# Three row tiles loaded whole and multiplied in two halves of their rows, at the end of a graph layer with layer norm

## The chip, the cores and the metric

One Trainium2 chip, one of its cores. The metric is the device time of one execution in microseconds (us). Kernels are compared by the median of their executions. A profiled execution also has a span, from the first to the last instruction that the profile shows; the execution's own time lies a little above it.

## The reference

```python
def _layernorm(x, axis=-1, eps=1e-05):
    m = jnp.mean(x, axis=axis, keepdims=True)
    v = jnp.var(x, axis=axis, keepdims=True)
    return (x - m) / jnp.sqrt(v + eps)

def reference(x, adj, W, b):          # x 8192 x 64, adj 8192 x 8192, W 64 x 64, all float32
    h = x @ W
    return _layernorm(x + (adj @ h + b), axis=-1)
```

`adj` is read once: 8192 x 8192 x 4 bytes, 268 MB. Everything else is small.

## The kernel before

**Tiles.** The 8192 rows of `adj` are taken in 64 tiles of 128 rows (numbers 0 to 63), and four tiles make one of 16 blocks (0 to 15, `LAST` is 15). A tile is laid over the 128 partitions so that a partition holds a quarter of a row, 2048 numbers. It arrives in four parts (`SPT`, 32 rows each), each one indirect DMA of GpSimd (POOL) into a ring of five tiles (`load_part`, L501). The slot of tile n is that of tile n - 5, so its loads wait until that tile has been multiplied (`done_with`).

**Turning.** VectorE (DVE) transposes each part in place in squares of 32 x 32 (`turn`, L459), and counts `part_turned`.

**Multiplying.** TensorE (PE) then takes 64 chunks. For chunk c the stationary operand is `h[:, c, :]` (128 x 64) and the moving one is 32 columns of each of the four parts, so 128 columns (`multiply`, L343). Even chunks add into partitions 0 to 63 of a PSUM bank, odd ones into 64 to 127, which are two groups of 64 columns of the array. In the profile a float32 product is two MATMUL and two LDWEIGHTS records, so a tile has 128 of each. Tiles 0 to 55 go in pairs of 256 columns (`multiply_pair`, L338), tiles 56 to 63 one by one. `add_x` (L351) adds the residual `x` in four records of 64 columns, all into partitions 0 to 63.

**After a tile.** ScalarE (ACT) moves the sums with the bias to `sum_t` (L289, `sum_left`). For blocks 0 to 14 ACT reorders them (`stage`), PE turns them to rows (`to_rows`, L358), ACT keeps the rows (`keep_rows`), DVE takes mean and variance (`row_stats`), POOL the root (`block_rstd`), DVE the shift (`row_shift`), ACT normalises (`normalise`) and SyncE (SP) stores. For block 15, the last, each tile goes alone: `tile_to_rows` (L364) on PE, `tile_moments` on DVE, the root on POOL, `tile_apply` on ACT (tiles 60 and 61) or on DVE (62 and 63), and a store each.

**The end.** Tiles 61 to 63 are cut into lots of columns: 61 and 62 into two of 1024, 63 into four of 512 (`LOTS`; a lot still is four DMAs, L562, into `piece` indices). DVE turns a 1024 lot in four instructions, the first three 512 lots in two, the last in four. PE starts on a lot when all of its rows are turned (`lot_turned`). Tile 60 is loaded whole, like the tiles ahead of it (`END` is 61).

**Order of the work.** Every engine runs its own list as written by hand, in order. On DVE `row_stats(13)` stands behind tile 60, `row_shift(13)` behind the first lot of tile 62, `row_stats(14)` and `tile_moments(0)` and `(1)` behind tile 62, `row_shift(14)` behind the first lot of tile 63, `tile_moments(2)` behind its third, and `tile_moments(3)` with the two `tile_apply` at the end. On POOL `block_rstd(13)` stands behind the loads of the first lot of tile 63, `block_rstd(14)` and the roots of the last four tiles behind all loads; a `drain` stands ahead of the third. SP holds the stores of blocks 7 to 14 back (eight DMAs of four blocks each, L192) until the last lot has landed (L202).

Of the kernel before, what the change touches and what calls it, by code (L numbers as in the profile page):

```python
# [5 lines left out]
def gnn_residual_layernorm(nc: bass.Bass, x: bass.AP, adj: bass.AP, w: bass.AP, bias: bass.AP, out: bass.AP):  # L6
# [18 lines left out]
    P = 128  # L25
    SQ = 32
# [30 lines left out]
    TURN = 1024  # L57
    POOLED = 2
    assert TPB == NQ and N == QUAD * NQ and (LAST - KEPT) % TOGETHER == 0
# [5 lines left out]
    with ctx:  # L65
# [25 lines left out]
        moments = sb("moments", [P, TPB, 2])  # L91
        rstd = sb("rstd", [P, 2, TPB])
        shift = sb("shift", [P, 2, TPB])
        eps = sb("eps", [P, TPB])
        minus_half = sb("minus_half", [P, TPB])
        var_eps = sb("var_eps", [P, 2, TPB])
# [4 lines left out]
        late_scaled = sb("late_scaled", [P, POOLED])  # L101
        late_shift = sb("late_shift", [P, POOLED])
        minus_one = sb("minus_one", [P, POOLED])
# [38 lines left out]
        late_scaled_ready = sem("late_scaled_ready")  # L142
        late_shift_ready = sem("late_shift_ready")
# [9 lines left out]
        normed = x_t[:, :, :, :].rearrange("k v a r -> k (v a r)").rearrange("k (b w) -> k b w", b=BLOCKS)  # L153

# [24 lines left out]

        def bank(n):  # L180

            return acc[BANKS[n // 2] if n < PAIRED else n % 2]
# [3 lines left out]
        @block.sync  # L186
        def _(sp):
            sp.dma_start(x_sb, x.rearrange("(p m) k -> p m k", m=XP)).then_inc(x_landed, 16)
            def store(b, blocks):
                sp.wait_ge(normed_ready, b + blocks)  # L190
                for j in range(TPB):
                    sp.dma_start(out_v[j][:, b:b + blocks],  # L192
                                 normed[j:P:TPB, b:b + blocks]).then_inc(stored, 16)

            for b in range(KEPT):
                store(b, 1)
# [11 lines left out]
            sp.wait_ge(stored, (KEPT + (LAST - KEPT) // TOGETHER) * TPB * 16)  # L208
            sp.wait_ge(last_stored, TPB * 16)

        @block.scalar
        def _(act):
# [42 lines left out]
            def tile_apply(t):  # L255
                act.wait_ge(late_shift_ready, t + 1)
                nc.scalar.activation(late_normed[:, t, :], late_ps[t][:, 0:F], ACT.Identity,
                                     bias=late_shift[:, t:t + 1], scale=late_rstd[:, t:t + 1]
                                     ).then_inc(late_applied, 1)
# [19 lines left out]
            for n in range(PAIRED, TILES):  # L279
                b, t = divmod(n, TPB)  # L280
                if n == PAIRED:
                    keep_rows(PAIRS - 2)
                elif n == PAIRED + 1:
                    keep_rows(PAIRS - 1)
                elif b == LAST and t == 1:
                    keep_rows(PAIRS)
                    keep_rows(PAIRS + 1)
                act.wait_ge(tile_done, n + 1)
                nc.scalar.activation(sum_t[:, b % 2, t * P:(t + 1) * P], bank(n)[:, 0:P], ACT.Identity,  # L289
                                     bias=bias_col[:, 0:1]).then_inc(sum_left, 1)  # L290
                if n == PAIRED:
                    stage(PAIRS - 1)
                elif t == TPB - 1 and b == LAST - 1:
                    stage(PAIRS)
                    normalise(LAST - 3)
                elif b == LAST and t == 0:
                    stage(PAIRS + 1)
                elif b == LAST and t == 1:
                    normalise(LAST - 2)
                    tile_apply(0)  # L300
                    normalise(LAST - 1)
                elif b == LAST and t == 2:
                    tile_apply(1)
# [4 lines left out]
        def _(pe):  # L308
# [37 lines left out]
            def add_x(sums, v, a):  # L346

                for e in range(2):
                    at = sums[0:F, :].rearrange("k (v e r) -> k e v r", e=2, r=SQ)[:, e]  # L350
                    nc.tensor.matmul(at, ident[:, e * F:(e + 1) * F], x_t[:, bass.ds(v, VPT), a, :],  # L351
                                     start=False, stop=False)
# [39 lines left out]
            for n in range(PAIRED, TILES):  # L392
# [3 lines left out]
                if n < END:  # L396
                    pe.wait_ge(part_turned, (n + 1) * SPT)
                    for chunk in range(CHUNKS):
                        last = multiply(n, chunk, ring[:, :, n % RING, chunk * SQ:(chunk + 1) * SQ])
                        if chunk == 1:  # L400
                            add_x(bank(n)[:, 0:P], n // NQ * VPT, n % NQ)
                        elif chunk == CHUNKS // 4 and b == LAST and t > 0:
                            tile_to_rows(t - 1)
                        elif chunk == CHUNKS // 2 and t < 2:
                            j = PAIRS - 2 + t + (HALF if b == LAST else 0)
                            pe.wait_ge(rows_left, j)
                            to_rows(j)
                else:
                    for k, at, width, lot in lots(n):
                        pe.wait_ge(lot_turned, lot_turns[n, k])  # L410
                        for c in range(width // SQ):
                            last = multiply(n, at // SQ + c, lot[:, :, c * SQ:(c + 1) * SQ])
                            if k == 0 and c == 1:
                                add_x(bank(n)[:, 0:P], n // NQ * VPT, n % NQ)
                            elif k == 0 and c == 8:
                                tile_to_rows(t - 1)
                            elif k == 0 and c == 24 and n == END:
                                pe.wait_ge(rows_left, PAIRS + 1)
                                to_rows(PAIRS + 1)
# [4 lines left out]
        def _(dve):  # L424
# [13 lines left out]
            def row_shift(b):  # L438
# [5 lines left out]
                nc.vector.scalar_tensor_tensor(shift[:, i, :], moments[:, :, 0], -1.0, rstd[:, i, :],  # L444
                                               ALU.mult, ALU.mult).then_inc(shift_ready, 1)

            def tile_moments(t):
# [3 lines left out]
                nc.vector.bn_aggr(late_moments[:, t, :], late_stats[:, t, :]).then_inc(late_moments_ready, 1)  # L451

            def tile_apply(t):
                dve.wait_ge(late_rstd_ready, t + 1)
# [6 lines left out]
            for n in range(END):  # L461
                b, t = divmod(n, TPB)
                for s in range(SPT):
                    dve.wait_ge(part_landed[n % RING][s], (n // RING + 1) * 16)
                    turn(ring[:, s, n % RING, :].rearrange("p (c r) -> p c r", r=SQ)).then_inc(part_turned, 1)
                if t == 0 and b >= 2:
                    row_stats(b - 2)
                elif t == 2 and b >= 2:
# [22 lines left out]
        def _(pool):  # L491
# [22 lines left out]
            pool.memset(minus_one[:, :], -1.0).then_inc(rest_zeroed, 1)  # L514
# [8 lines left out]
            def block_rstd(b):  # L523
                pool.wait_ge(moments_ready, b + 1)
                pool.tensor_tensor(var_eps[:, b % 2, :], moments[:, :, 1], eps[:, :],
                                   ALU.add).then_inc(var_eps_ready, 1)
                pool.wait_ge(var_eps_ready, b + 1)
                pool.tensor_tensor(rstd[:, b % 2, :], var_eps[:, b % 2, :], minus_half[:, :],  # L528
                                   ALU.pow).then_inc(rstd_ready, 1)

            for n in range(END):
# [8 lines left out]
                if n == RING - 1:  # L540

                    pool.wait_ge(consts_ready, 1)
                    pool.wait_ge(rest_zeroed, 3)
# [26 lines left out]
            for t in range(TPB):  # L570
                if t == POOLED:

                    pool.drain()
# [3 lines left out]
                pool.wait_ge(var_eps_ready, LAST + t + 1)  # L578
                pool.tensor_tensor(late_rstd[:, t:t + 1], late_var[:, t:t + 1], minus_half[:, t:t + 1],
                                   ALU.pow).then_inc(late_rstd_ready, 1)  # L580
                if t >= POOLED:

                    continue
                pool.wait_ge(late_rstd_ready, t + 1)
# [30 lines left out]
```

## Time and profile before

| | |
|---|---|
| median of 3 executions | 663.62 us (663.61 to 664.48) |
| profiled execution, its own time | 663.67 us |
| its span | 661.9 us |
| PE busy | 555.2 us (84%) |
| DVE busy | 602.5 us (91%) |
| POOL busy | 292.3 us (44%) |
| ACT busy | 75.8 us (11%) |
| bytes of `adj` moved | 268.45 MB, 97.7% of the 16 DMA engines' span |
| mean DMA rate | 413 GB/s |

A busy share is over the whole span, and the change touches only the last 60 us. So the views that matter are the chain of waits (what released each step, followed back from the end) and the timelines of single engines in that stretch. A row "A B ENGINE L343 ... xN [C <-X]" starts at A us, lasts B us, merges N instructions, and its engine had been idle for C us until X released it. PEclk is the granted clock of TensorE as a share of 2.4 GHz.

### The profile page before, as it was taken

The numbers are of one execution on the slowest core, as the hardware profiler recorded it, in microseconds if no ns is written. First come the engines' busy times: TensorE is split into PE (matmuls) and PEld (weight loads), VectorE is DVE, ScalarE is ACT, GpSimd is POOL, SyncE is SP. The second block draws the span as 40 slices with busy tenths as digits, with TensorE's granted clock in tenths as the row PEclk, the third lists the DMA queues.
The fourth block names the chain that finished last, engine by engine and source line by source line (L and its number), as shares of the span: only waits on it lengthen the run. The fifth ranks groups of instructions, "written<-read, shape, count | busy, mean of one in ns | idle before, by whom it ended". The sixth has DMA issues, their size and how long they took to land.

```text
span 661.9 us, 11726 instructions
## 1 busy us (share of the span) xinstructions
PE 555.2 (84%) x5184; PEld 420.9 (64%) x5184; DVE 602.5 (91%) x415; ACT 75.8 (11%) x205; POOL 292.3 (44%) x368
## 2 busy tenths in 40 slices
PE   4598788799788998879888888987978988899797
PEld 4588556476555665556666655755655665579797
DVE  2998999999999999999999999999999999999995
ACT  3400000001010010101001010010101001011111
POOL 7714432425433244441435423354352445337762
PEclk9898889989889988989988899897999888999899
DMA  8999999999999999999999999999999999999995
GB/s 335 423 421 420 421 421 419 421 419 421 423 420 422 423 421 421 422 423 421 422 422 422 421 423 423 421 422 421 423 420 422 422 421 421 422 422 418 411 401 182
DMA packets 42204, 273.07 MB, mean 413 GB/s; under 512 B 5824, under 2 KB 7744, under 8 KB 10816
## 3 DMA queue, kind: packets, MB, share of 16 engines
q0 software_dynamic: 38720, 268.45, 97.7%
q1 hardware_dynamic: 3072, 4.16, 1.8%
q8 instruction: 19, 0.31, 0.2%
q10 hardware_dynamic: 384, 0.07, 0.1%
q14 instruction: 9, 0.07, 0.0%
HBM read 270.57 MB, written 2.10 MB: 412 GB/s over the span
## 4 chain that ended last, share of the span: by engine, by line
PE 42%; DMA 39%; POOL 9%; DVE 5%; issue 4%; POOLq 0%; ACT 0%
DMA ring<-in_adj_dram,quarter 39%; PE acc L338 34%; POOL ring L501 9%; DVE ring L459 5%; PE acc L343 5%; PE acc L351 1%; PE rows_ps L358 1%; POOL quarter L494 0%; PE late_ps L364 0%; PE h_ps L364 0%; POOLq L65 0%; ACT sum_t L289 0%; DVE late_normed L455 0%; POOL ident L516 0%; DVE late_stats L449 0%
## 5 line engine op out<-in xcount | busy, mean ns | idle before, releaser
L459 DVE STREAM_TRANSPOSE ring<-ring 128x2048 f32<-128x2048 f32 (+1 forms) x270 | 588.5, 2192 | 51.6 <-DMA ring<-in_adj_dram,quarter 49.5
L338 PE MATMUL acc<-ring,h 128*64 128x256 f32 x3584 | 451.9, 403 | 88.7 <-DVE ring L459 88.7
L338 PEld LDWEIGHTS acc<-ring,h 128*64 128x64 f32 x3584 | 310.8, 145 | 202.7 <-DVE ring L459 95.1
L501 POOL DMA_INDIRECT ring<-in_adj_dram,quarter x244 | 230.9, 947 | 340.3 <-PE acc L338 274.3
L343 PE MATMUL acc<-ring,h 128*64 128x128 f32 x1024 | 61.5, 277 | 4.2 <-DVE ring L459 4.2
L343 PEld LDWEIGHTS acc<-ring,h 128*64 128x64 f32 x1024 | 58.7, 139 | 5.1 <-issue 4.7
L273 ACT ACTIVATE sum_t<-acc,bias_col 128x256 f32<-128x256 f32 x22 | 10.4, 474 | 246.2 <-PE acc L338 246.2
L562 POOL DMA_INDIRECT ring<-in_adj_dram,piece x32 | 30.5, 953 | 9.5 <-issue 9.5
L245 ACT COPY rows_sb<-rows_ps 128x128 f32<-128x128 f32 x30 | 8.0, 266 | 210.6 <-PE rows_ps L358 210.6
L351 PEld LDWEIGHTS acc<-x_t,ident 128*64 128x64 f32 x256 | 26.7, 176 | 6.9 <-issue 4.1
L351 PE MATMUL acc<-x_t,ident 128*64 (+1 forms) x256 | 27.0, 263 | 0.0
L358 PEld LDWEIGHTS rows_ps<-fold,half_sum 128*128 128x128 f32 x120 | 15.6, 190 | 10.7 <-issue 10.7
L251 ACT ACTIVATE x_t<-rows_sb,shift,rstd 128x64 f32<-128x64 f32 x60 | 21.5, 429 | 0.0
L358 PE MATMUL rows_ps<-fold,half_sum 128*128 128x64 f32 x120 | 19.7, 287 | 0.0
L235 ACT COPY half_sum<-sum_t 128x256 f32<-128x256 f32 x30 | 19.4, 648 | 1.2
L316 PE MATMUL acc<-ident,ring 128*64 128x128 f32 x128 | 9.6, 314 | 8.6 <-DMA ring<-in_x_dram 8.6
L528 POOL TENSOR_TENSOR rstd<-var_eps,minus_half 128x4 f32<-128x4 f32 x15 | 15.6, 1039 | 1.2
L316 PEld LDWEIGHTS acc<-ident,ring 128*64 128x64 f32 x128 | 8.6, 162 | 9.3 <-POOL fold L521 8.6
L269 ACT ACTIVATE sum_t<-acc,bias_col 128x128 f32<-128x128 f32 x12 | 3.8, 364 | 61.2 <-PE acc L338 61.2
L431 DVE BATCH_NORM_STATS2 stats<-rows_sb 128x6 f32<-128x64 f32 x60 | 8.4, 202 | 0.0
L326 PE MATMUL h_ps<-w,x_t 128*128 128x128 f32 x64 | 7.5, 278 | 1.0 <-ACT x_t L220 1.0
L326 PEld LDWEIGHTS h_ps<-w,x_t 128*128 128x128 f32 x64 | 7.4, 191 | 1.2 <-issue 1.2
(36 smaller groups left out, 44.5 us busy)
## 6 DMA issues: line engine op xcount, KB each, us to landing
ring<-in_adj_dram,quarter POOLq DMA_INDIRECT x244, 17.4
ring<-in_x_dram SPq DMA_DIRECT2D x1, 2048.0 KB, 7.8
out_dram<-x_t SPq DMA_DIRECT2D x8, 128.0 KB
out_dram<-x_t SPq DMA_DIRECT2D x28, 32.0 KB
ring<-in_adj_dram,piece POOLq DMA_INDIRECT x32, 21.6
out_dram<-late_normed SPq DMA_DIRECT2D x3, 32.0 KB, 2.6
w<-in_L_gnn_W_dram ACTq DMA_DIRECT2D x2, 16.0 KB, 7.1
out_dram<-late_normed ACTq DMA_DIRECT2D x1, 32.0 KB, 1.5
```

The source lines that it names most:

```text
L235: nc.scalar.copy(half_sum[:, :, :].rearrange("m t (q j) -> m t q j", j=TPB), sum_t[:, b % 2, :].rearrange("m (j q t) -> m t q j", j=TPB, t ...
L251: last = nc.scalar.activation(normed[:, b, t * F:(t + 1) * F], rows_sb[:, b % 2, t, :], ACT.Identity, bias=shift[:, b % 2, t:t + 1], scale ...
L316: last = nc.tensor.matmul(xt_ps[g % 2][e * F:(e + 1) * F, n * P:(n + 1) * P], x_sb[:, e * SQ + g * GROUP + n, :], ident[:, :], start=True, ...
L326: last = nc.tensor.matmul(h_ps[g % 2][:, n * 2 * F:(n + 1) * 2 * F], x_t[:, g * GROUP + n, :, :].rearrange("k a r -> k (a r)"), w2[:, :, : ...
L338: return nc.tensor.matmul(bank(2 * i)[e * F:(e + 1) * F, 0:2 * P], h[:, chunk, :], rows, start=(chunk < 2), stop=(chunk >= CHUNKS - 2))
L343: return nc.tensor.matmul(bank(n)[e * F:(e + 1) * F, 0:P], h[:, chunk, :], rows, start=(chunk < 2), stop=(chunk >= CHUNKS - 2))
L351: nc.tensor.matmul(at, ident[:, e * F:(e + 1) * F], x_t[:, bass.ds(v, VPT), a, :], start=False, stop=False)
L358: last = nc.tensor.matmul(rows_ps[:, t * F:(t + 1) * F], half_sum[:, t, :], fold[:, :], start=True, stop=True)
L459: return nc.vector.transpose(at, at)
L501: pool.indirect_dma_start(ring[:, s, n % RING, :], None, adj_quarters, bass.IndirectOffsetOnAxis(ap=quarter[:, j:j + 1], axis=0),).then_in ...
L528: pool.tensor_tensor(rstd[:, b % 2, :], var_eps[:, b % 2, :], minus_half[:, :], ALU.pow).then_inc(rstd_ready, 1)
L562: pool.indirect_dma_start(place[:, s, :], None, adj.rearrange("n (a w) -> (n a) w", w=width), bass.IndirectOffsetOnAxis(ap=piece[:, lot, s ...
```

## The change

Tiles 61 and 62 are loaded whole as well (`END` is 63 now), so only tile 63 is in lots, three of them: 1024, 512, 512. Tiles 60, 61 and 62 (`HALVED` to `END`) are multiplied in two halves of their rows: PE waits for parts 0 and 1, runs all 64 chunks on 64 columns, then waits for parts 2 and 3 and runs all 64 chunks again. `add_x` and the small products are spread over the halves. On POOL the root of block 14 also takes the variances of tiles 60 and 61, in one call over six columns, and what made their own roots and shifts is gone. ACT applies tiles 60 and 61 behind tile 62's sums, issues their stores, and issues the last two of the eight held stores.

```diff
-    LOTS = {TILES - 3: (1024, 1024), TILES - 2: (1024, 1024), TILES - 1: (512, 512, 512, 512)}
+    LOTS = {TILES - 1: (1024, 512, 512)}
     END = TILES - len(LOTS)
+    HALVED = TILES - TPB
+    PARTS = SPT // 2
...
+    WIDE = TPB + POOLED
+    ACT_STORES = 2
...
@@ sync
-            for t in range(POOLED):
-                sp.wait_ge(late_applied, t + 1)
-                sp.dma_start(out_tile[t], late_normed[:, t, :]).then_inc(last_stored, 16)
             for s in range(SPT):
                 sp.wait_ge(lot_landed[TILES - 1, len(LOTS[TILES - 1]) - 1][s], 16)
-            for b in range(KEPT, LAST, TOGETHER):
-                store(b, TOGETHER)
+            for b, j in kept[:len(kept) - ACT_STORES]:
+                sp.wait_ge(normed_ready, b + TOGETHER)
+                sp.dma_start(out_v[j][:, b:b + TOGETHER], normed[j:P:TPB, b:b + TOGETHER]).then_inc(stored, 16)
@@ scalar
                 elif b == LAST and t == 1:
                     normalise(LAST - 2)
-                    tile_apply(0)
+                elif b == LAST and t == 2:
                     normalise(LAST - 1)
-                elif b == LAST and t == 2:
-                    tile_apply(1)
+                    for late in range(POOLED):
+                        tile_apply(late)
+                    for late in range(POOLED):
+                        act.wait_ge(late_applied, late + 1)
+                        act.dma_start(out_tile[late], late_normed[:, late, :]).then_inc(last_stored, 16)
+                    for s in range(SPT):
+                        act.wait_ge(lot_landed[TILES - 1, len(LOTS[TILES - 1]) - 1][s], 16)
+                    for first, j in kept[len(kept) - ACT_STORES:]:
+                        act.wait_ge(normed_ready, first + TOGETHER)
+                        act.dma_start(out_v[j][:, first:first + TOGETHER],
+                                      normed[j:P:TPB, first:first + TOGETHER]).then_inc(stored, 16)
@@ tensor
+            def multiply_half(n, half, chunk):
+                e = chunk % 2
+                return nc.tensor.matmul(bank(n)[e * F:(e + 1) * F, half * P // 2:(half + 1) * P // 2], h[:, chunk, :],
+                                        ring[:, half * PARTS:(half + 1) * PARTS, n % RING, chunk * SQ:(chunk + 1) * SQ],
+                                        start=(chunk < 2), stop=(chunk >= CHUNKS - 2))
...
+                elif n < END:
+                    for half in range(2):
+                        pe.wait_ge(part_turned, n * SPT + (half + 1) * PARTS)
+                        for chunk in range(CHUNKS):
+                            last = multiply_half(n, half, chunk)
+                            if chunk == 1:
+                                add_x(bank(n)[:, half * P // 2:(half + 1) * P // 2], n // NQ * VPT + half, n % NQ, 1)
+                            elif half == 0 and chunk == 16 and t > 0:
+                                tile_to_rows(t - 1)
+                            elif half == 0 and chunk == 48 and t < HALF:
+                                pe.wait_ge(rows_left, PAIRS + t)
+                                to_rows(PAIRS + t)
@@ vector
+                    if n == END - 1 and s == PARTS - 1:
+                        row_shift(LAST - 2)
...
+            row_stats(LAST - 1)
+            tile_moments(0)
+            tile_moments(1)
             for n in LOTS:
...
-                    if (n, k) == (TILES - 2, 0):
-                        row_shift(LAST - 2)
-                    elif (n, k) == (TILES - 2, 1):
-                        row_stats(LAST - 1)
-                        tile_moments(0)
-                        tile_moments(1)
-                    elif (n, k) == (TILES - 1, 0):
+                    if (n, k) == (TILES - 1, 0):
                         row_shift(LAST - 1)
-                    elif (n, k) == (TILES - 1, 2):
+                    elif (n, k) == (TILES - 1, 1):
                         tile_moments(2)
@@ gpsimd
             def block_rstd(b):
+                cols = columns(b)
                 pool.wait_ge(moments_ready, b + 1)
+                if b == LAST - 1:
+                    pool.wait_ge(late_moments_ready, POOLED)
...
             block_rstd(LAST - 1)
-            for t in range(TPB):
-                if t == POOLED:
-                    pool.drain()
+            pool.drain()
+            for t in range(POOLED, TPB):
...
-                pool.tensor_tensor(late_scaled[:, t:t + 1], late_moments[:, t, 0:1], late_rstd[:, t:t + 1],
-                                   ALU.mult).then_inc(late_scaled_ready, 1)
-                pool.wait_ge(late_scaled_ready, t + 1)
-                pool.tensor_tensor(late_shift[:, t:t + 1], late_scaled[:, t:t + 1], minus_one[:, t:t + 1],
-                                   ALU.mult).then_inc(late_shift_ready, 1)
```

## Rows read from the trace of the kernel before

**Rows 1.** The page: busy time by engine, and granted clock in 40 slices

```profile
PE 555.2 (84%) x5184; PEld 420.9 (64%) x5184; DVE 602.5 (91%) x415; ACT 75.8 (11%) x205; POOL 292.3 (44%) x368
PEclk9898889989889988989988899897999888999899
```

**Rows 2.** Chain of waits from 590 us on: start us, us, what held the chain

```profile
598.13 22.87 DMA ring<-in_adj_dram,quarter
...
621.03 2.32 DVE ring L459
...
623.49 0.70 PE acc L343 x4
...
651.03 6.27 PE acc L343 x110
```

**Rows 3.** Timeline of DVE: whole parts, turned as they land

```profile
603.62 2.31 DVE L459 STREAM_TRANSPOSE ring<-ring 128x2048 f32<-128x2048 f32 x1
...
621.03 2.31 DVE L459 STREAM_TRANSPOSE ring<-ring 128x2048 f32<-128x2048 f32 x1 [0.20 <-DMA ring<-in_adj_dram,quarter]
```

**Rows 4.** Timeline of DVE from 623 us to the end

```profile
623.26 0.56 DVE L431 BATCH_NORM_STATS2 stats<-rows_sb 128x6 f32<-128x64 f32 x4
...
624.16 13.60 DVE L459 STREAM_TRANSPOSE ring<-ring 128x1024 f32<-128x1024 f32 x12
637.69 0.12 DVE L444 SCALAR_TENSOR_TENSOR shift<-moments,rstd 128x4 f32<-128x4 f32 x1
637.73 5.07 DVE L459 STREAM_TRANSPOSE ring<-ring 128x1024 f32<-128x1024 f32 x4
642.72 0.56 DVE L431 BATCH_NORM_STATS2 stats<-rows_sb 128x6 f32<-128x64 f32 x4
...
644.28 2.35 DVE L459 STREAM_TRANSPOSE ring<-ring 128x1024 f32<-128x1024 f32 x2
...
651.13 0.19 DVE L449 BATCH_NORM_STATS2 late_stats<-late_ps 128x6 f32<-128x64 f32 x1
...
651.46 2.46 DVE L459 STREAM_TRANSPOSE ring<-ring 128x512 f32<-128x512 f32 x4
```

**Rows 5.** Timeline of ACT: the sums of tiles 57, 58, 60, 61, 62, 63

```profile
604.87 0.37 ACT L289 ACTIVATE sum_t<-acc,bias_col 128x128 f32<-128x128 f32 x1 [3.32 <-PE acc L343]
611.89 0.37 ACT L289 ACTIVATE sum_t<-acc,bias_col 128x128 f32<-128x128 f32 x1 [6.66 <-PE acc L343]
...
633.38 0.37 ACT L289 ACTIVATE sum_t<-acc,bias_col 128x128 f32<-128x128 f32 x1 [9.96 <-PE acc L343]
...
641.86 0.37 ACT L289 ACTIVATE sum_t<-acc,bias_col 128x128 f32<-128x128 f32 x1 [4.19 <-PE acc L343]
...
649.59 0.37 ACT L289 ACTIVATE sum_t<-acc,bias_col 128x128 f32<-128x128 f32 x1 [1.40 <-PE acc L343]
...
657.33 0.37 ACT L289 ACTIVATE sum_t<-acc,bias_col 128x128 f32<-128x128 f32 x1 [7.07 <-PE acc L343]
```

**Rows 6.** Timeline of PE: 64 column products between 128 column ones

```profile
641.66 0.28 PE L351 MATMUL acc<-x_t,ident 128*64 128x64 f32 x2
641.77 0.27 PE L343 MATMUL acc<-ring,h 128*64 128x128 f32 x1
641.78 0.28 PE L351 MATMUL acc<-x_t,ident 128*64 128x64 f32 x2
```

**Rows 7.** Timeline of PE's weight loads in 637.23 to 637.31 us

```profile
637.24 0.20 PEld L343 LDWEIGHTS acc<-ring,h 128*64 128x64 f32 x4
```

**Rows 8.** Timeline of PE: idle gaps ahead of tiles

```profile
273.31 0.65 PE L338 MATMUL acc<-ring,h 128*64 128x256 f32 x4 [2.54 <-DVE ring L459]
...
613.52 0.44 PE L343 MATMUL acc<-ring,h 128*64 128x128 f32 x4 [1.68 <-DVE ring L459]
...
623.49 0.70 PE L343 MATMUL acc<-ring,h 128*64 128x128 f32 x4 [2.56 <-DVE ring L459]
```

**Rows 9.** Windows behind such gaps: us, busy us (records) by engine, PEclk, DMA share, GB/s

```profile
613.50:617.00 3.50, 3.48 (x65) 3.50 (x67) 3.29 (x2) 0.00 (x0) 2.58 (x4) 1.00 1.01 421
623.50:627.00 3.50, 3.50 (x38) 3.50 (x40) 3.46 (x10) 0.00 (x0) 2.92 (x4) 0.56 1.03 410
...
273.40:276.80 3.40, 3.40 (x37) 3.05 (x39) 3.20 (x2) 0.02 (x1) 2.65 (x3) 1.00 1.02 424
```

**Rows 10.** Timeline of POOL: last issue, and the root behind the drain

```profile
640.85 0.95 POOL L562 DMA_INDIRECT ring<-in_adj_dram,piece  x1 [0.30 <-issue]
...
644.05 1.04 POOL L528 TENSOR_TENSOR rstd<-var_eps,minus_half 128x4 f32<-128x4 f32 x1
...
656.26 0.19 POOL L576 TENSOR_TENSOR late_var<-late_moments,eps 128x1 f32<-128x1 f32 x1 [8.53 <-issue]
```

**Rows 11.** Timeline of SP: the stores behind the last landing

```profile
652.68 5.71 SPq L192 DMA_DIRECT2D out_dram<-x_t  x8
659.97 0.34 SPq L207 DMA_DIRECT2D out_dram<-late_normed  x1
```

More of the change, by code:

```diff
@@ L90, in gnn_residual_layernorm @@
         stats = sb("stats", [P, TPB, 6])
[L91 to L96, printed above, removed]
+        moments = sb("moments", [P, WIDE, 2])
+        rstd = sb("rstd", [P, 2, WIDE])
+        shift = sb("shift", [P, 2, WIDE])
+        eps = sb("eps", [P, WIDE])
+        minus_half = sb("minus_half", [P, WIDE])
+        var_eps = sb("var_eps", [P, 2, WIDE])
         late_stats = sb("late_stats", [P, TPB, 6])
@@ L153, in gnn_residual_layernorm @@
         normed = x_t[:, :, :, :].rearrange("k v a r -> k (v a r)").rearrange("k (b w) -> k b w", b=BLOCKS)
+        kept = [(b, j) for b in range(KEPT, LAST, TOGETHER) for j in range(TPB)]
         def lots(n):
@@ L178, in done_with, with columns @@
             return n // 2 * 2 + 2 if n < PAIRED else n + 1
+        def columns(b):
+            return WIDE if b == LAST - 1 else TPB
         def bank(n):
@@ L188, in _ @@
             sp.dma_start(x_sb, x.rearrange("(p m) k -> p m k", m=XP)).then_inc(x_landed, 16)
-            def store(b, blocks):
-                sp.wait_ge(normed_ready, b + blocks)
+            for b in range(KEPT):
+                sp.wait_ge(normed_ready, b + 1)
                 for j in range(TPB):
[L192 to L196, printed above, removed]
-            for t in range(POOLED):
-                sp.wait_ge(late_applied, t + 1)
-                sp.dma_start(out_tile[t], late_normed[:, t, :]).then_inc(last_stored, 16)
+                    sp.dma_start(out_v[j][:, b:b + 1], normed[j:P:TPB, b:b + 1]).then_inc(stored, 16)
             for s in range(SPT):
                 sp.wait_ge(lot_landed[TILES - 1, len(LOTS[TILES - 1]) - 1][s], 16)
-            for b in range(KEPT, LAST, TOGETHER):
-                store(b, TOGETHER)
+            for b, j in kept[:len(kept) - ACT_STORES]:
+                sp.wait_ge(normed_ready, b + TOGETHER)
+                sp.dma_start(out_v[j][:, b:b + TOGETHER], normed[j:P:TPB, b:b + TOGETHER]).then_inc(stored, 16)
             sp.wait_ge(late_normed_ready, TPB - POOLED)
             sp.dma_start(out_tile[TPB - 1], late_normed[:, TPB - 1, :]).then_inc(last_stored, 16)
-            sp.wait_ge(stored, (KEPT + (LAST - KEPT) // TOGETHER) * TPB * 16)
+            sp.wait_ge(stored, (KEPT * TPB + len(kept)) * 16)
             sp.wait_ge(last_stored, TPB * 16)
@@ L255, in tile_apply @@
             def tile_apply(t):
-                act.wait_ge(late_shift_ready, t + 1)
+                act.wait_ge(shift_ready, LAST)
+                i, at = (LAST - 1) % 2, TPB + t
                 nc.scalar.activation(late_normed[:, t, :], late_ps[t][:, 0:F], ACT.Identity,
-                                     bias=late_shift[:, t:t + 1], scale=late_rstd[:, t:t + 1]
+                                     bias=shift[:, i, at:at + 1], scale=rstd[:, i, at:at + 1]
                                      ).then_inc(late_applied, 1)
@@ L344, in multiply, with add_x @@
                                         start=(chunk < 2), stop=(chunk >= CHUNKS - 2))
-            def add_x(sums, v, a):
+            def multiply_half(n, half, chunk):
[3 more added lines that the diff above has]
+                                        start=(chunk < 2), stop=(chunk >= CHUNKS - 2))
+            def add_x(sums, v, a, count=VPT):
                 for e in range(2):
                     at = sums[0:F, :].rearrange("k (v e r) -> k e v r", e=2, r=SQ)[:, e]
-                    nc.tensor.matmul(at, ident[:, e * F:(e + 1) * F], x_t[:, bass.ds(v, VPT), a, :],
+                    nc.tensor.matmul(at, ident[:, e * F:(e + 1) * F], x_t[:, bass.ds(v, count), a, :],
                                      start=False, stop=False)
@@ L401, in _ @@
                             add_x(bank(n)[:, 0:P], n // NQ * VPT, n % NQ)
[L402 to L407, printed above, removed]
+                        elif chunk == CHUNKS // 2 and t < HALF:
+                            pe.wait_ge(rows_left, PAIRS - 2 + t)
+                            to_rows(PAIRS - 2 + t)
+                elif n < END:
[10 more added lines that the diff above has]
+                                to_rows(PAIRS + t)
                 else:
@@ L416, in _ @@
                                 tile_to_rows(t - 1)
-                            elif k == 0 and c == 24 and n == END:
-                                pe.wait_ge(rows_left, PAIRS + 1)
-                                to_rows(PAIRS + 1)
                 last.then_inc(tile_done, 1)
@@ L443, in row_shift @@
                     dve.wait_ge(normed_ready, b - 1)
-                nc.vector.scalar_tensor_tensor(shift[:, i, :], moments[:, :, 0], -1.0, rstd[:, i, :],
+                cols = columns(b)
+                nc.vector.scalar_tensor_tensor(shift[:, i, 0:cols], moments[:, 0:cols, 0], -1.0, rstd[:, i, 0:cols],
                                                ALU.mult, ALU.mult).then_inc(shift_ready, 1)
```

27 lines of the change are left out of this document (10 added, 17 removed).

## The prediction

> **What bounds the kernel now.** I read the page first, then the chain of waits, then each engine's timeline at the end. The page has DVE at 91% and PE at 84% [rows 1], but these are means over stages. Up to 621 us the chain is a load in flight [rows 2]: whole parts are turned the moment they land, eight of them from 603.62 to 621.03 us, so one per 17.41 / 7 = 2.487 us [rows 3], while a turn itself takes 2.23 us (621.03 to 623.26, the next instruction [rows 3, 4]). Loads set that pace. From 623.49 us the chain is PE alone up to 657.3 us [rows 2]: PE starts tile 60 late, since it waits for all four parts, and then never waits for data again. So the last 34 us are four tiles of PE work, 60 to 63. DVE runs beside it without a gap of note and ends its last turn at 651.46 + 2.46 = 653.92 us [rows 4], 3.4 us ahead of PE's end. Behind PE's end stand the last sums at 657.33 us [rows 5] and a tail to the end of the span at 661.9 us, 4.5 us.
>
> PE's prices come from the starts of ACT's sums, which follow the last product of a tile at once [rows 5]. Tile 58, plain: 611.89 - 604.87 = 7.02 us. Tile 62, with one `tile_to_rows`: 649.59 - 641.86 = 7.73, so that costs 0.71. Tile 61, with `to_rows` too: 641.86 - 633.38 = 8.48, so that costs 0.75. Tile 63 is 7.74.
>
> **What the change does to DVE.** The number of turned columns is the same. Tiles 61 and 62 go in 8 turns of 2048 instead of 16 of 1024; twelve of 1024 took 637.69 - 624.16 = 13.53 us, 1.13 each or 2.26 for 2048 columns [rows 4], against 2.23, which is nothing. What differs is how late the last one may start. Today the last four turns of tile 62 come 1.27 us apart (5.07 / 4, over the bare 1.13), so they follow the landings, and tile 62 is turned at 642.72 [rows 4]. With whole parts the last part of tile 62 is the eighth behind 621.03: it lands at about 621.03 + 8 x 2.487 = 640.93. DVE is free then (623.26 + 0.90 of statistics = 624.16, + 7 x 2.23 = 639.8). It is turned at 640.93 + 2.23 = 643.16, 0.44 us later than now; the coarser grain costs what the quicker landing gives, and a little more. Then the statistics of block 14 and of two late tiles as before, 644.28 - 642.72 = 1.56, to 644.72. From there to `tile_moments(2)` DVE had six turns and a shift in 651.13 - 644.28 = 6.85 us [rows 4]; the six are now four (lot of 1024) and two (first 512). The lot of 1024 is turned after four of them, at 644.72 + 6.85 - 2 x 1.13 = 649.3, and the very last turn ends at 653.92 + 0.44 = 654.4.
>
> **PE, tile by tile.** PE starts 0.15 us behind a turn's end (623.34 against 623.49 [rows 2, 3]). The unknown is the price p of a record of 64 columns. The bound from above is that it costs as much as one of 128, 7.02 / 128 = 55 ns, since each needs its own weight load and these are doubled in number. The bound from below is 7.02 / 256 = 27 ns. Nearest are the `add_x` records [rows 6]: two start at 641.66 and two at 641.78, so one per 60 ns or a little less in one group of columns, while the other group still started its 128 column product at 641.77. Two groups side by side would then give p = 29 to 30 ns. That needs weight loads for both groups at once: four started in 0.20 - 0.14 = 0.06 us [rows 7], two for each group. I take p = 29, so half a tile, 128 records and `add_x` beside them, is 3.8 us (3.9 with 0.1 for a half's `add_x`), and keep 27 and 55 as ends. What no row shows is whether PE can be fed at this rate for long: today a load and a product share 55 ns.
>
> PE leaves tile 59 at 620.93 (623.49 - 2.56 [rows 8]). Parts 0 and 1 of tile 60 are turned by then, so it goes on at once instead of waiting to 623.49: tile 60 is 2 x 3.9 + 0.75, to 629.5; tile 61, 2 x 3.9 + 0.75 + 0.71, to 638.8. The first half of tile 62 has its parts at 621.03 + 6 x 2.487 + 2.31 = 638.3, so it starts at 638.8 and ends at 643.4; the second half needs part 3, 643.24 + 0.15 = 643.4. It ends at about 647.3. Now PE is ahead of the data and waits for the 1024 lot: 649.35 + 0.15 = 649.5. **So the 2.5 us of idle that the halves remove at tile 60 come back as 2 us of idle ahead of tile 63**, and from 649.5 tile 63 costs 7.74 plus 0.27 for a product's way through an empty array (0.27 us is one record [rows 6]): sums at 657.5 against 657.33 [rows 5]. The last two lots don't bind: last turn 654.4 + 0.15, 32 products at 55 ns and 0.27 give 656.6.
>
> PE has 2.1 us in hand by this (649.5 - 647.4), over six halves of 128 records: p may be 29 + 2.1 / 0.768 = 32 ns before the end moves at all. Beyond, each ns costs 0.768 us.
>
> **What hides beside it.** POOL issues 12 loads fewer. The loads of tile 63's first lot wait for tile 58 (611.89 [rows 5]), and then POOL waits in `block_rstd(13)` for statistics at 624.16; queued behind are eight loads of the 512 lots, 1.25 us each, so they are issued by 636 instead of the last at 640.85 [rows 10]. They are to land at 646 to 652: hidden. If that cover went, each us late would be one. The roots of tiles 60 and 61 leave POOL's list; block 14's root over six columns instead of four costs perhaps 0.3 on 1.04 us [rows 10] and is wanted by `row_shift(14)` at 649.3, 3 us later. The `drain` starts about 1 us earlier, and its 8.53 us [rows 10] end ahead of 656; the last root is wanted at 658.9. `row_shift(13)` behind part 1 of tile 62 waits for nothing.
>
> ACT gains four DMA issues, two applies and two waits between the sums of 62 and 63, and whoever waits for the sums of 63 is the end itself. They start behind `row_shift(14)` at 649.35: 1.43 + 0.8 of activations, two stores at 0.35, two at 5.71 / 8 = 0.71 [rows 11], done at 653.7, 3.8 us ahead of the sums of 63. SP keeps six of the eight held stores, behind a landing that is no later; the last store (659.97 [rows 11]) never waited for them. All of this costs nothing.
>
> **The sum.** 657.33 becomes 657.5, the tail of 4.5 us stays: +0.2 on the profiled execution's 663.67 (661.9 of span and 1.8 around it, 0.05 above the median of 663.62): **663.9 us**.
>
> **Rivals.** (a) Half products don't come at half price. At p = 55 PE's four tiles grow by (55 - 32) x 0.768 = 17.7 us: 681.6. At 41, a load and 64 columns one after the other in each group, half of 55 + 27: +6.9, 670.8. For it speaks that no row shows loads and products at twice today's rate for more than a few records; against it [rows 6] and [rows 7]. It decides from 32 ns on. In the Trainium skill, "TensorE: Matmul & The Clock Gate", section "LDWEIGHTS (loading the stationary operand)", a load takes its columns divided by 1.2 in ns, 53 for these 64, whatever is streamed; were the loads one after another, the sum by that price would be some 680. The trace has four of them starting within 60 ns, against the one-after-another reading, and the same page's section "Back-to-back issue gap" says that load and product together set the spacing, which is this rival's case.
>
> (b) The clock. An idle gap ahead of tile 63 is new, where PE had none. Behind the gap of 1.68 us at 611.8 the granted clock stayed 1.00, behind that of 2.56 at 620.9 it fell to 0.56 (partly 1.2 GHz), behind one of 2.54 at 270.8 it stayed 1.00 [rows 8, 9]. A gap of 2 us lies between. The fall cost tile 60 633.38 - 623.49 = 9.9 us against 7.02 + 0.75 + 0.27 + 0.1 = 8.1, some 1.8 us. On tile 63, where nothing is left to absorb it, up to 1.8: 665.7, or part of that if it starts within the gap.
>
> (c) Faster by over 1.3 us needs tile 63 to start by 648, that is its 1024 lot turned 1.3 us sooner than the landings and the statistics allow by [rows 3, 4]. That takes loads at another pace once they are whole; about 662.
>
> **Chances.** Forecast 0.42 (its own range 663.1 to 664.6); (b) 0.22; (a) 0.27, of which 0.12 at 32 to 39 ns and 0.15 above; (c) 0.09. A measurement of this kernel can tell about 0.2%, 1.3 us, from no change. Within it lie the forecast, half of (b) and a little of (a): 0.54. Slower: 0.37. Faster: 0.09. The range holds the forecast, (b) and (a) up to 39 ns, (39 - 32) x 0.768 = 5.4 us above: 662.6 to 669.3. It leaves out about 0.2: the rest of (a) and half of (c).
>
> **What would show it.** Tile 60's first 64 column product at 620.9, the three tiles' sums at about 629.5, 638.8 and 647.3, a wait of PE for DVE of about 2 us ahead of tile 63, its sums at 657.5, DVE's last turn at 654.4. Wrong would be: PE without a gap between tiles 61 and 63 (then p is over 32 ns), or a granted clock under 1 in 649 to 657 us, or ACT's issues running past PE's last product.

## The result, and the profile after

The changed kernel takes **671.0 us** (median of 4, 670.45 to 671.49) against 663.62 (median of 4): ratio 1.0112, 95% interval 1.01 to 1.0124, 7.4 us slower. The forecast was 663.9, the range ended at 669.3. The profiled execution took 671.0 us, its span is 668.7. Of the 7.3 us between the two profiled executions 6.8 lie in the span and 0.5 outside it (2.3 against 1.8), which no row explains.

PE's timeline in the stretch that the change touches, without the rows of `add_x`:

```profile
621.27 3.00 PE L362 MATMUL acc<-ring,h 128*64 128x64 f32 x93
624.19 0.66 PE L378 MATMUL rows_ps<-fold,half_sum 128*128 128x64 f32 x4
...
626.85 3.66 PE L362 MATMUL acc<-ring,h 128*64 128x64 f32 x118 [0.39 <-issue]
...
630.34 0.22 PE L362 MATMUL acc<-ring,h 128*64 128x64 f32 x1
...
633.06 0.97 PE L362 MATMUL acc<-ring,h 128*64 128x64 f32 x26 [2.20 <-issue]
...
639.27 0.27 PE L362 MATMUL acc<-ring,h 128*64 128x64 f32 x1 [1.19 <-issue]
...
645.47 0.46 PE L362 MATMUL acc<-ring,h 128*64 128x64 f32 x6 [2.14 <-issue]
...
651.77 0.57 PE L362 MATMUL acc<-ring,h 128*64 128x64 f32 x13 [1.69 <-issue]
...
657.81 6.33 PE L357 MATMUL acc<-ring,h 128*64 128x128 f32 x110
```

Two things are to be seen. Where PE runs, it runs as forecast: 118 product records start from 626.85 us on and the next at 630.34, so 29.6 ns each. But five times it stands still inside a half tile, for 0.39, 2.20, 1.19, 2.14 and 1.69 us, 7.6 us together, and the trace names no releaser ("issue"): no part, no sum, no semaphore was missing. PE's waits from 600 us on, of the changed kernel:

```profile
PE acc L362 <- issue: 7.6, 5, 2.2
```

In the kernel before PE had no such gap in this stretch, it waited for parts to be turned and once for sums:

```profile
PE acc L343 <- DVE ring L459: 4.2, 2, 2.6
PE late_ps L364 <- ACT sum_t L289: 0.5, 1, 0.5
```

The gaps have a beat. PE goes on at 626.85, 633.06, 639.27, 645.47 and 651.77 us, so every 6.2 to 6.3 us, and between two of these moments it starts 256 records, 127 or 128 of them MATMUL and the rest LDWEIGHTS.

ACT's timeline, the sums of tiles 59 to 63, which answer to [rows 5]:

```profile
621.17 0.37 ACT L294 ACTIVATE sum_t<-acc,bias_col 128x128 f32<-128x128 f32 x1 [8.52 <-PE acc L357]
...
630.49 0.37 ACT L294 ACTIVATE sum_t<-acc,bias_col 128x128 f32<-128x128 f32 x1 [6.85 <-PE acc L362]
...
645.84 0.37 ACT L294 ACTIVATE sum_t<-acc,bias_col 128x128 f32<-128x128 f32 x1 [8.48 <-PE acc L362]
...
656.24 0.37 ACT L294 ACTIVATE sum_t<-acc,bias_col 128x128 f32<-128x128 f32 x1 [8.72 <-PE acc L362]
...
664.17 0.37 ACT L294 ACTIVATE sum_t<-acc,bias_col 128x128 f32<-128x128 f32 x1 [5.66 <-PE acc L357]
```

Tile 60 is done at 630.5, 2.9 us sooner than before, tile 61 at 645.8, 4.0 later, and the last sums come at 664.17 instead of 657.33, the 6.8 us of the span. DVE now waits for PE in the middle of its list, where it never did (its timeline; compare [rows 4]):

```profile
647.47 0.23 DVE L476 BATCH_NORM_STATS2 late_stats<-h_ps 128x6 f32<-128x64 f32 x1 [2.34 <-PE h_ps L384]
...
657.92 0.23 DVE L476 BATCH_NORM_STATS2 late_stats<-late_ps 128x6 f32<-128x64 f32 x1 [3.17 <-PE late_ps L384]
```

What came at the pace of the gaps is in the list of DMA queues. This is the page's row of the changed kernel:

```profile
q8 instruction: 22, 0.36, 0.2%
```

### The profile page after: what moved, and what is told of

It reads as the page before. It is cut to its first block, busy times and chain, and to the rows that moved or that the text cites. A ratio compares the mean times of both kernels' runs of the same rounds, so it can differ in the third digit from the quotient of the medians.

```text
span 668.7 us, 12468 instructions
## 1 busy us (share of the span) xinstructions
PE 559.0 (84%) x5580; PEld 424.1 (63%) x5580; DVE 602.6 (90%) x407; ACT 75.6 (11%) x205; POOL 276.4 (41%) x327
## 4 chain that ended last, share of the span: by engine, by line
PE 41%; DMA 39%; POOL 9%; DVE 5%; issue 5%; POOLq 0%; ACT 0%
DMA ring<-in_adj_dram,quarter 39%; PE acc L352 33%; POOL ring L528 8%; DVE ring L487 5%; PE acc L362 4%; PE acc L357 2%; PE rows_ps L378 1%; PE acc L371 1%; POOL quarter L521 0%; PE late_ps L384 0%; PE h_ps L384 0%; POOLq L73 0%; ACT sum_t L294 0%; DVE late_normed L483 0%; POOL ident L542 0%
## 5 line engine op out<-in xcount | busy, mean ns | idle before, releaser
L487 DVE STREAM_TRANSPOSE ring<-ring 128x2048 f32<-128x2048 f32 (+2 forms) x262 | 588.3, 2255 | 53.0 <-DMA ring<-in_adj_dram,quarter 50.3
L528 POOL DMA_INDIRECT ring<-in_adj_dram,quarter x252 | 238.5, 947 | 346.8 <-PE acc L352 278.5
L357 PE MATMUL acc<-ring,h 128*64 128x128 f32 x640 | 37.5, 273 | 1.5 <-DVE ring L487 1.5
L362 PE MATMUL acc<-ring,h 128*64 128x64 f32 x768 | 26.1, 224 | 7.6 <-issue 7.6
L371 PE MATMUL acc<-x_t,ident 128*64 (+2 forms) x268 | 28.3, 262 | 0.0
L557 POOL TENSOR_TENSOR rstd<-var_eps,minus_half 128x4 f32<-128x4 f32 (+1 forms) x15 | 15.9, 1060 | 1.2
L591 POOL DMA_INDIRECT ring<-in_adj_dram,piece x12 | 11.4, 953 | 5.0 <-issue 3.2
L554 POOL TENSOR_TENSOR var_eps<-moments,eps 128x4 f32<-128x4 f32 (+1 forms) x15 | 3.2, 212 | 19.9 <-DVE moments L479 12.3
```

Of the source, the lines that this page charges most:

```text
L357: return nc.tensor.matmul(bank(n)[e * F:(e + 1) * F, 0:P], h[:, chunk, :], rows, start=(chunk < 2), stop=(chunk >= CHUNKS - 2))
L362: return nc.tensor.matmul(bank(n)[e * F:(e + 1) * F, half * P // 2:(half + 1) * P // 2], h[:, chunk, :], ring[:, half * PARTS:(half + 1) * ...
L487: return nc.vector.transpose(at, at)
L528: pool.indirect_dma_start(ring[:, s, n % RING, :], None, adj_quarters, bass.IndirectOffsetOnAxis(ap=quarter[:, j:j + 1], axis=0),).then_in ...
L557: pool.tensor_tensor(rstd[:, b % 2, 0:cols], var_eps[:, b % 2, 0:cols], minus_half[:, 0:cols], ALU.pow).then_inc(rstd_ready, 1)
L591: pool.indirect_dma_start(place[:, s, :], None, adj.rearrange("n (a w) -> (n a) w", w=width), bass.IndirectOffsetOnAxis(ap=piece[:, lot, s ...
```

## The experiments

The theory after this reading (S, supply): with products of 64 columns PE uses up a packet of 256 records in 128 x 30 ns = 3.8 us, while beside full load traffic a packet takes about 6 us; so PE runs dry. Its rival R: PE can't take records at such a rate for long, wherever they come from. W: the halves' waits do it.

**Twice the same instructions.** Control and experiment. Both leave out half of the sums of tiles 60 to 62: both passes read parts 0 and 1 and write the same 64 columns. Against the changed kernel the small products stand elsewhere, and one product more ends each tile. The experiment differs from the control by a hardware loop of two turns alone.

```diff
+                    if t > 0:
+                        tile_to_rows(t - 1)
-                    for half in range(2):
+                    for half in range(2):                                    # control
+                    with nc.Fori(0, 2, 1, engines=[ENG.PE]) as half:         # looped
+                        pe.wait_ge(part_turned, half * PARTS + (n * SPT + PARTS))
                         for chunk in range(CHUNKS):
-                            last = multiply_half(n, half, chunk)
+                            last = multiply_half(n, 0, chunk)
...
+                    if t < HALF:
+                        pe.wait_ge(rows_left, PAIRS + t)
+                        to_rows(PAIRS + t)
```

> Control for the next run. The changed kernel, but for tiles 60 to 62 both passes read parts 0 and 1 and write the same 64 columns (so half of these tiles' sums is missing), and the two small products to rows stand ahead of and behind a tile's two passes instead of inside the first. Same number, size and order of the 64 column products, same waits. Theory S (supply): PE runs dry because its instructions come in blocks of 256 records and a block takes about 6.2 us while the loads fill the DMA engines, and 128 products of 64 columns use one up in 3.9 us. Theory R (rate): PE cannot take more than one record per 24 ns for long, wherever they come from. Theory W (waits): the idle comes from the halves' waits for DVE. S and R: 6 to 8 us of idle that nothing released between 621 and 658 us, time 670 to 673 us. W: idle put down to DVE instead.

Measured: 672.18 us (671.39 to 673.64), ratio 1.0123 (1.0107 to 1.014).

> The control with one edit: the two passes of a tile are a hardware loop of two turns on PE, so the same instructions are used twice and a tile needs half as many new ones. Everything that PE executes is the same. S: no unexplained idle of over 0.5 us inside a tile, tiles 60, 61, 62 done at about 629, 638 and 647.5 us, tile 63's sums at 657.5 to 658, time 664 to 665 us. R: as the control, 670 to 673 us. W: as the control.

Measured: 666.82 us (664.59 to 667.49), ratio 1.0036 (1.0022 to 1.005), 5.4 us below its control with every product the same. PE's waits from 615 us on, of the control:

```profile
PE acc L362 <- issue: 4.1, 3, 2.0
PE acc L371 <- issue: 2.2, 1, 2.2
...
PE acc L434 <- issue: 0.6, 1, 0.6
```

and of the looped kernel:

```profile
PE acc L362 <- issue: 2.0, 1, 2.0
```

6.9 us of unexplained idle became 2.0. R falls: tiles 60 and 61 ran through, 256 product records each in 8 us, without a gap. So does W, since the waits are the same. The expected 664 to 665 us was missed: two of the six executions took 664.59 and 664.89 us, the other four 666.7 to 667.5, and the profiled one is the slowest, 667.49. Its PE timeline:

```profile
635.05 3.75 PE L362 MATMUL acc<-ring,h 128*64 128x64 f32 x122
...
646.53 0.86 PE L362 MATMUL acc<-ring,h 128*64 128x64 f32 x13 [1.97 <-issue]
...
647.42 5.30 PE L362 MATMUL acc<-ring,h 128*64 128x64 f32 x122
```

One gap stayed, near the end of tile 62's first turn, where the instructions are new. PE goes on 2.4 us behind the start of a packet again (644.10 us), but the packet before that had started at 634.30, almost 10 us earlier. So a pace of one packet per 6.2 us, which is S as I stated it, doesn't give this gap; why that packet came so late isn't shown. The looped kernel's windows, before the gap and behind it (us, busy us (records) of PE, PEld, DVE, ACT, POOL, PEclk, DMA share, GB/s):

```profile
640.60:644.60 4.00, 3.96 (x124) 3.81 (x123) 3.76 (x11) 0.85 (x3) 0.00 (x0) 1.00 1.03 404
647.40:652.50 5.10, 5.10 (x127) 5.10 (x127) 4.56 (x5) 0.00 (x0) 0.00 (x0) 0.67 0.37 144
```

The granted clock fell behind the gap of 2.0 us, and the 122 records that took 3.75 us before it took 5.30: with the gap some 3.5 us.

**The rate without loads, and with them.**

```diff
             tile_to_rows(TPB - 1)
+            for _ in range(6):                    # 9 in tail_with_loads
+                for chunk in range(CHUNKS):
+                    e = chunk % 2
+                    nc.tensor.matmul(acc[2][e * F:(e + 1) * F, 0:P // 2], h[:, chunk, :],
+                                     ring[:, 0:PARTS, 0, chunk * SQ:(chunk + 1) * SQ],
+                                     start=(chunk < 2), stop=(chunk >= CHUNKS - 2))
```

> The changed kernel with six more passes of 128 records of 64 columns behind its last product, into a bank that nobody reads; by then every load has landed. S: a block of instructions comes faster once the loads are gone, so the 768 product records run at 30 to 33 ns, 23 to 25 us in all. R: 48 ns each, 37 us.

Measured, in PE's timeline of this kernel (689.28 us in all):

```profile
664.24 22.62 PE L451 MATMUL acc<-ring,h 128*64 128x64 f32 x768
```

29.5 ns for each record, 768 in a row, no gap (one execution, like the next run). The second kernel adds, on POOL behind its last root, `wait_ge(tile_done, TILES)` and twelve loads of whole parts into slots 1, 2 and 4.

> The changed kernel with nine more passes of 128 records of 64 columns behind its last product (1152 product records), and, once tile 63 is multiplied, twelve more whole-part loads into ring slots that PE no longer reads, some 30 us of full traffic beside those products. S as a matter of traffic: the first blocks run at 29.5 ns as in tail_products (768 in 22.62 us without a gap), then with the loads in flight each block of 256 records takes 6.0 to 6.5 us, so unexplained gaps of 1 to 2.5 us come back, five or more, and the 1152 take 45 us or more. If instead the gaps come from something else in the 60 us before the end (the order of the code, DVE, ACT), the 1152 take 34 us without a gap.

Measured, in its PE timeline (711.65 us in all):

```profile
663.92 10.83 PE L453 MATMUL acc<-ring,h 128*64 128x64 f32 x363
677.23 5.50 PE L453 MATMUL acc<-ring,h 128*64 128x64 f32 x128 [2.49 <-issue]
683.43 3.95 PE L453 MATMUL acc<-ring,h 128*64 128x64 f32 x128 [0.70 <-issue]
690.17 3.95 PE L453 MATMUL acc<-ring,h 128*64 128x64 f32 x128 [2.79 <-issue]
696.37 3.95 PE L453 MATMUL acc<-ring,h 128*64 128x64 f32 x128 [2.25 <-issue]
...
700.92 8.32 PE L453 MATMUL acc<-ring,h 128*64 128x64 f32 x277 [0.60 <-issue]
```

Here the mechanism stands alone: bursts of exactly 128 product records, which with their loads are one packet of 256, at full pace, and between them gaps; the starts lie 6.2, 6.7 and 6.2 us apart. Packets start at 674.93, 681.03, 687.57, 693.92 and 698.38 us, and PE goes on 2.3 to 2.6 us behind each. The gaps come with the loads and end with them. By these rows the 1152 took 709.24 - 663.92 = 45.3 us, against 34 at the pace of the run before. (In the first burst behind a gap the clock fell as well: 5.50 us for 128.) Instruction packets in 21 us, from the list of DMA queues of tail_products, 667 to 688 us:

```profile
q8 instruction: 6, 0.10, 1.7%
```

and of tail_with_loads, 674 to 695 us:

```profile
q0 software_dynamic: 1199, 8.76, 99.7%
q8 instruction: 4, 0.07, 1.2%
```

The load queue takes 99.7% of the engines' time, and four packets come, for which PE stands still, instead of six, for which it doesn't. A packet's own transfer takes about as long in both windows, 0.94 to 1.10 us and 0.88 to 1.08, so the delay lies ahead of it or behind it.

**What the parts of the change cost alone.** First the loads and lots as changed, the products whole:

```diff
-                    for half in range(2):
-                        pe.wait_ge(part_turned, n * SPT + (half + 1) * PARTS)
+                    pe.wait_ge(part_turned, (n + 1) * SPT)
                     for chunk in range(CHUNKS):
-                        last = multiply_half(n, half, chunk)
+                        last = multiply(n, chunk, ring[:, :, n % RING, chunk * SQ:(chunk + 1) * SQ])
```

> The changed kernel with tiles 60 to 62 multiplied in one pass of 128 columns behind all four parts; loads, lots, root and stores stay as changed. S and R: no unexplained idle of over 0.5 us. Tile 60 from 623.6, tile 61 from about 633.5, tile 62 can't start before its last part is turned, 643.4, and is done at 651.3, tile 63 at 659: 665.3 us, 1.7 above the kernel before and 5.7 below the changed one. If the loads or the lots are what costs, it stays near 671.

Measured: 666.32 us (665.97 to 666.52), ratio 1.0039 (1.0025 to 1.0053). Its PE timeline:

```profile
643.26 0.44 PE L357 MATMUL acc<-ring,h 128*64 128x128 f32 x4 [1.07 <-DVE ring L486]
...
651.38 0.34 PE L371 MATMUL acc<-x_t,ident 128*64 128x64 f32 x3
```

Tile 62 starts when its last part is turned, 643.3 us, and tile 63 at some 651.2, as worked out; the whole is 1 us above what was expected. So of the 7.4 us, loading 61 and 62 whole costs 2.7 by itself, and the halves, which were to win that back, add 4.7.

Then the stores on two queues and the one root, with loads, lots and products of the kernel before (`LOTS`, `HALVED = END`, and DVE's places for the statistics as they were):

> The kernel before with only the change's one root for block 14 and tiles 60 and 61 and its stores on two queues: lots, loads and products as before. As predicted these cost nothing: 663.6 us, ratio 1.000 within 0.0005. If they are part of the 7.4 us, above.

Measured: 663.22 us (662.57 to 663.89), ratio 0.9992 (0.9983 to 1.0001). No cost of theirs shows.

Then the kernel before with tile 60 alone in halves (`if n == TILES - TPB:` with the changed kernel's two passes, ahead of `if n < END:` on PE):

> The kernel before with one edit: tile 60 alone is multiplied in two halves of its rows; loads, lots, roots and stores as before. 128 products more instead of 384. S: tile 60 starts at 620.9 instead of 623.5 and uses up what is in stock, one gap of 0.4 us, sums of tile 60 at 629.5 (633.4 before); tiles 61 to 63 take 256 records in 7 us or more, slower than the 6.2 us of a block, so no gap. Then PE waits for lots and the end hangs on DVE's last turn at 653.9 + 0.15 + 1.75 + 0.27: sums of 63 at 656.1, 1.2 us earlier: 662.4 us, ratio 0.998. If any halving costs what the change does per tile (7.4 / 3), it is 666 us.

Measured: 664.0 us (663.17 to 664.9), ratio 1.0006 (0.9997 to 1.0015). Not faster. Its PE timeline:

```profile
626.09 3.54 PE L348 MATMUL acc<-ring,h 128*64 128x64 f32 x114 [0.41 <-issue]
...
632.28 1.24 PE L343 MATMUL acc<-ring,h 128*64 128x128 f32 x10 [1.98 <-issue]
```

and its window behind the second gap:

```profile
632.60:635.80 3.20, 3.20 (x27) 2.75 (x25) 3.20 (x4) 0.00 (x0) 2.34 (x3) 0.50 1.03 410
```

I had expected no gap once products are whole again, but tile 61 starts with an empty stock: the 2.5 us won at tile 60 go into 0.41 + 1.98 us of gaps and a stretch at 1.2 GHz (granted clock 0.50).

> The same one halved tile and the lots of the kernel before, with the change's one root for block 14 and tiles 60 and 61, and its stores on two queues. If those cost nothing and give nothing, as predicted: as tile60_halved within 0.3 us, 662.4. If they give something at the tail, below it.

Measured: 663.67 us (662.88 to 665.54), ratio 0.9999 (0.999 to 1.0008), with the same two gaps. No gain either.

**An early start without more records.** Tile 60 in two lots of 1024 columns, with `row_stats(13)` and `block_rstd(12)` moved along:

```diff
-    LOTS = {TILES - 3: (1024, 1024), TILES - 2: (1024, 1024), TILES - 1: (512, 512, 512, 512)}
+    LOTS = {TILES - 4: (1024, 1024), TILES - 3: (1024, 1024), TILES - 2: (1024, 1024), TILES - 1: (512, 512, 512, 512)}
```

> The kernel before with tile 60 loaded in two lots of 1024 columns, as tiles 61 and 62 are, and multiplied lot by lot in products of 128 columns. It gives PE the early start that the halves were to give, with not one record more on PE (four loads and four turns more elsewhere). S: no unexplained idle of over 0.5 us; tile 60 goes on at about 620.9 instead of 623.5, its sums at 629.2; from there the end hangs on DVE's last turn, 654 + 0.15 + 1.75 + 0.27, sums of 63 at 656.1: 662.4 us, ratio 0.998. If the idle behind tile 59 was not worth anything to the end, 663.6.

Measured: 667.99 us (664.68 to 668.88), ratio 1.0065 (1.0052 to 1.0078). The profiled execution is the fastest of the five, 664.68 us, 1.0 above the kernel before; the other four took 666.42 to 668.88, and no trace shows what they lost. In this one PE goes on to tile 60 at once and has no unexplained gap, as expected, but the four more loads lengthen POOL's list. POOL's timeline:

```profile
645.91 0.94 POOL L564 DMA_INDIRECT ring<-in_adj_dram,piece  x1 [0.30 <-issue]
```

and the waits of all engines from 590 us on:

```profile
ACT late_normed L257 <- POOL late_shift L592: 10.5, 1, 10.5
...
PE late_ps L364 <- ACT sum_t L289: 3.4, 2, 2.9
...
DVE shift L444 <- POOL rstd L530: 1.2, 1, 1.2
```

The last load is issued 5 us later than in [rows 10], the roots behind it too, ACT stands in `tile_apply(0)` with tile 62's sums queued behind it, and PE waits 2.9 us for those. With the one root, which is to take ACT's wait away:

> The same with the change's one root for block 14 and tiles 60 and 61 and its stores on two queues: 662.4 us if these are worth nothing, as the prediction had it, 662.0 if the 0.35 us that stores_and_root was below the kernel before are real.

Measured: 666.44 us (664.24 to 666.87), ratio 1.0037 (1.0025 to 1.0049). In its profiled execution, 665.01 us, PE no longer waits for ACT that long, but DVE waits 1.45 us for the root, and its last four turns start at 654.12 instead of 651.46 [rows 4]. In these two traces the later issue of the loads and of the roots used up what the early start of PE gave. What the early start is worth by itself, and what the slower executions lost, isn't shown.

> The changed kernel with tile 63 in four lots of 512 instead of 1024, 512, 512. Prediction's step: the 1024 lot would keep PE idle for 2 us ahead of tile 63. With the gaps in the supply of instructions PE comes to tile 63 at 656, over 4 us behind that lot, so the cut of the lot changes nothing: 671 us. If the lot still mattered, 669.

Measured: 670.57 us in one execution, the gaps much as in the changed kernel (6.3 us in four). As expected, the lot doesn't bind there.

No kernel here beats the kernel before clearly; stores_and_root is nearest, and its interval touches 1.

## Why the prediction was wrong, point by point

- **The price of a record, p = 29 ns**: right. 29.5 over 768 records, 29.6 in the changed kernel between gaps. The 3.9 us for a half, `add_x` included, measured 3.97 in halves_looped (630.88 to 634.85 us).
- **Half a tile in 3.9 us, so that PE has 2.1 us in hand**: this step failed. It took the price of a record from a stretch of four and used it for 768, and put the supply of instructions at nothing. The prediction said that no row showed whether PE can be fed so fast for long, gave the rival 0.27, and then cut its range at 39 ns. Measured, the supply added 7.6 us of gaps. As an estimate, tile 62's sums, at 656.24, would without them have come at 648.6 (1.3 later than the 647.3 of the sum), about 0.9 before the lot of 1024 was due at 649.5 (in halves_looped, where it didn't wait for PE, it was turned at 649.6); that much of the gaps is hidden, and the other 6.7 us are the difference between 664.17 and the forecast 657.5. The 0.5 us outside the span are the rest of the miss.
- **Rival (a)**: right in its sign and place, wrong in its cause. It is not a price per record but a packet of 256 in some 6.2 us, 48 ns for a product record and its load as long as the loads of `adj` run. That its 670.8 us at 41 ns lies next to the measured 671.0 is luck. The weight loads one after another, by the rule of the Trainium skill, "TensorE: Matmul & The Clock Gate", section "LDWEIGHTS (loading the stationary operand)", that it weighed, didn't happen: they kept pace at 29.5 ns.
- The Trainium skill, "Runtime: NRT & Kernel Launch", section "Instruction fetch mechanics", says that instructions stream in blocks of 16 KiB, 256 instructions, while the engine works on the current ones, and that crossing into the next is "mostly hidden". The trace agrees on the block (22 packets in 0.36 MB, 256 records between two gaps) and differs on the cost: 0.4 to 2.2 us for each of five here. The prediction has no term for it, though the page of the kernel before has a row for queue 8, 19 packets.
- **Loads and DVE**: right to 0.7 us for the whole parts. Tile 62 turned at 643.8 (643.16 forecast), whole_products started tile 62 at 643.26 (643.4 forecast). The lots came late: the one of 1024 was turned at 652.4 instead of 649.3, and the last turn ended at 660.7 instead of 654.4. The prediction had DVE wait for nothing from PE, and its `tile_moments` ahead of the lots waited 2.34 and 3.17 us. PE came to tile 63 later still, so the 2 us of idle ahead of tile 63 never showed, and the late lots cost nothing by themselves.
- **Root, stores, drain, ACT's issues at nothing**: right, ratio 0.9992. The root over six columns took 1.36 us, the 0.3 more that were guessed.
- **Rival (b), the clock**: not in the profiled execution of the changed kernel, whose granted clock stayed 1.00 up to its last products in spite of gaps of 2.20 and 2.14 us; but it came in halves_looped (0.67 behind 2.0 us) and in tile60_halved (0.50 behind 1.98 us). Shortly behind the gap of 2.14 us 29 product records took 1.13 us in the changed kernel, and the same 29 took 1.99 in tail_products, behind a gap of 2.13. What decides between them isn't shown.

## What to carry to other kernels

Before cutting a product into narrower ones, count instructions, not only columns: beside loads that fill the DMA engines, PE got 256 records per 6.2 us here, and a stream that needs them faster ran in bursts of 128 MATMUL records with gaps that no semaphore explains. In a profile, look for idle put down to "issue" that comes back at an even beat, and for the packets of the instruction queue. A loop whose turns reuse the same instructions took away most of the gaps here (6.9 us became 2.0), and an early start by columns instead of rows had none. Neither gave a kernel faster than the one before: the first still lost a gap and clock, the second issued its loads later.

## What the runs showed that I had not expected

A queue with 0.2% of the engines' time can hold up PE: beside full loads a packet of instructions starts when PE has almost used up what it has, 0.3 to 2.2 us before each of the five gaps, and PE goes on some 2.5 us later. In the kernel before a plain tile, about one packet, took 7.0 us, and the packets from 593 us on start 7.3 us or more apart up to 644 us; against the 6.2 us of the supply that is not far off, so the kernel had run close to this limit without showing it.

Three things stay open: at what moment PE asks for the next packet, how many it holds in stock, and how full the DMA engines must be. On the last, the fifth packet of the changed kernel started at 649.35 us, when the loads had thinned out to some 200 GB/s, and PE still went on only 2.4 us later.
